# Normalising stacked attention: sums turned by VectorE in 32x32 blocks instead of by TensorE

**Trace summary.** One profiled execution on the slowest core, in us unless ns is written; L12 is line 12 of the kernel. 1 busy time (PEld: TensorE's weight loads), 2 busy tenths in 40 slices (PEclk: granted clock), 3 DMA queues, 4 the chain that ended last, 5 costly groups with the idle time before them and its releaser, 6 DMA issues. The chain is left out here.

```text
span 944.0 us, 13589 instructions
## 1 busy us (share of the span) xinstructions
PE 582.4 (62%) x5214; PEld 341.2 (36%) x5214; DVE 543.8 (58%) x1126; ACT 345.1 (37%) x560; POOL 143.3 (15%) x101
## 2 busy tenths in 40 slices
PE   4579976386380527725655628679963687368733
PEld 3247774254230414403333315443341244124412
DVE  2868835665578546488000246467762586667567
ACT  3034423264655224534222324633322143313423
POOL 2764401000012010000000000005620000400031
PEclk9889967557675665865555555769976577755665
DMA  9200002100000040000000130000003000400000
GB/s 369 122 1 0 1 0 78 62 5 2 1 0 0 5 134 4 3 0 1 1 1 2 36 104 4 3 0 1 0 5 127 10 3 7 134 2 3 2 0 23
DMA packets 20010, 29.62 MB, mean 31 GB/s; under 512 B 3758, under 2 KB 15470, under 8 KB 19438
## 3 DMA queue, kind: packets, MB, share of 16 engines
q1 hardware_dynamic: 13470, 20.93, 6.4%
q10 hardware_dynamic: 6480, 7.87, 2.5%
HBM read 11.56 MB, written 0.52 MB: 13 GB/s over the span
## 5 line engine op out<-in xcount | busy, mean ns | idle before, releaser
L926 DVE TENSOR_REDUCE row_max<-psum 128x8 f32<-128x1024 f32 x80 | 97.9, 1224 | 93.8 <-PE psum L690 93.8
L820 ACT ACTIVATE probsT<-psum 128x1024 f32<-128x1024 f32 x64 | 65.6, 1024 | 39.9 <-PE psum L716 39.5
L690 PE MATMUL psum<-scratch 48*128 48x128 bf16 x640 | 47.0, 295 | 43.2 <-DMA scratch<-scratch 22.3
L734 PE MATMUL psum<-probsT,values 128*18 128x128 f32 x1024 | 59.4, 373 | 6.5 <-DVE probsT L961 3.3
L1913 PE MATMUL psum<-normedT_padded,weights_L 128*128 128x512 f32 x128 | 61.6, 626 | 0.0
L1744 PE MATMUL psum<-scratch,weights_L 128*32 128x8 f32 x1016 | 37.7, 212 | 37.0 <-ACT scratch L1770 37.0
L891 POOL TENSOR_TENSOR scratch<-scratch 128x1024 bf16<-128x1024 f32 x5 | 10.6, 2120 | 321.9 <-ACT scratch L802 321.9
L690 PEld LDWEIGHTS psum<-scratch 48*128 48x128 bf16 x640 | 28.7, 127 | 78.5 <-issue 47.8
L1715 DVE TENSOR_TENSOR residual<-residual,psum 128x1024 f32<-128x1024 f32 x1 | 1.2, 1220 | 82.8 <-PE psum L1757 82.8
L716 PE MATMUL psum<-scratch 51*128 51x128 bf16 x640 | 45.1, 285 | 0.1
L1744 PEld LDWEIGHTS psum<-scratch,weights_L 128*32 128x32 f32 x1016 | 25.7, 141 | 53.4 <-ACT scratch L1770 50.3
(11 more groups left out here) (325 smaller groups left out, 1286.9 us busy)
## 6 DMA issues: line engine op xcount, KB each, us to landing
scratch<-scratch SPq DMA_DIRECT2D x30, 128.0 KB
scratch<-scratch ACTq DMA_DIRECT2D x30, 128.0 KB
scratch<-scratch SPq DMA_DIRECT2D x60, 64.0 KB
scratch<-scratch ACTq DMA_DIRECT2D x60, 64.0 KB
weights_L<-in_L SPq DMA_DIRECT2D x1, 2644.0 KB, 21.2
weights_L<-in_L SPq DMA_DIRECT2D x1, 2561.0 KB, 26.8
weights_L<-in_L SPq DMA_DIRECT2D x1, 2515.5 KB, 11.8
weights_L<-in_L SPq DMA_DIRECT2D x1, 1958.0 KB, 15.4
```

Of the source, the lines that this page charges most:

```text
L690: last = pe.matmul(by_batch(t)[:, i], tile_of(query_stack, t, HB * h + i, b), tile_of(key_stack, t, HB * h + i, b), start=alone, stop=alon ...
L734: last = pe.matmul(psum[LAT * i:LAT * i + 2 * (HD + 1), 6, h * T:(h + 1) * T], values[:, b, HB * h + i, (HD + 1) * t:(HD + 1) * (t + 2)], ...
L820: act.activation(flat(probsT[:, heads]), banks(2 + 2 * h, 2) if bias is None else flat(biased_scores[:, heads]), ACT.Exp, scale=scale if b ...
L926: vec.tensor_reduce(out, psum[:, 0:2, :].rearrange("p t (i k) -> p t i k", k=T), AXIS_X, ALU.max).then_inc(half_max, 1)
```

**Old kernel.**

| what | us |
|---|---|
| median of 3 runs | 948.4 (945.64 to 951.55) |
| the profiled execution, its span | 946.05, 944.0 |
| TensorE busy (matmuls) | 582.4 (62%) |
| VectorE busy | 543.8 (58%) |
| ScalarE busy | 345.1 (37%) |
| mean granted TensorE clock, share of full speed | 0.681 |

**Computes.**

```python
Q = (query @ Wq + bq).reshape(B, Tq, H, hd).transpose(0, 2, 1, 3)
...
attn = jnp.einsum('bhqd,bhkd->bhqk', Q, K) * scale
attn = attn + bias[None]
attn = jax.nn.softmax(attn, axis=-1)
out = jnp.einsum('bhqk,bhkd->bhqd', attn, V)
return out.transpose(0, 2, 1, 3).reshape(B, Tq, D) @ Wo + bo
```

**Modification.** In the five stacked attentions VectorE now reads the weighed values from PSUM itself and transposes them in 32x32 blocks into SBUF, inverts the sums, multiplies in two instructions into `scaled_sums`, and transposes the 128x128 result in 32x32 blocks again, so that `normed` holds features on partitions. `take_sums` and `turn_sums` go. The weighed values alternate between the banks 6 and 7 by batch, and so do the turned peaks. `turn_peaks(b + 1)` stands behind `turned(b, 0)`, where `turn_peaks(b + 2)` stood at the end of the step of batch b; `take_peaks(b + 1)` stands between the two exponentials of batch b instead of `take_peaks(b + 2)` behind them. A bank is no longer cleared at the start. The stage that follows multiplies `normed` by the output weights at once; after L2 the logarithm reads `normed`. The latent attention of L0 keeps the old path (`turned=False`). In the loops over batches below, the first is that of TensorE and the second that of ScalarE; `normalise` is VectorE's. The host orders the features of the value and output weights to fit the blocks.

```diff
 def weigh(b, h):
-    if h == 0 and b:
-        pe.wait_ge(sums_taken, done + b)
-    if b == 0 or h == 1:
-        pe.wait_ge(peaks_copied, done + min(b + 2 + h, B))
+    if h == 0 and b >= 2:
+        pe.wait_ge(sums_taken, done + b - 1)
+    if h == 0:
+        pe.wait_ge(peaks_copied, done + min(b + 2, B))
...
-                last = pe.matmul(psum[LAT * i:LAT * i + 2 * (HD + 1), 6, h * T:(h + 1) * T],
-                                 values[:, b, HB * h + i, (HD + 1) * t:(HD + 1) * (t + 2)],
+                last = pe.matmul(psum[LAT * i:LAT * i + 2 * (HD + 1), 6 + b % 2, h * T:(h + 1) * T],
+                                 values[:, b, 2 * i + h, (HD + 1) * t:(HD + 1) * (t + 2)],
                                  probsT[:, HH * h + HB * t + i], start=t == 0, stop=t == 1)
...
-def turn_sums(b):
-    pe.wait_ge(sums_taken, done + b + 1)
-    if b:
-        pe.wait_ge(results_made, done + b)
-    for h in range(2):
-        last = pe.transpose(by_batch(7)[:, h], small_sums[:, h], ident)
-    last.then_inc(sums_turned, 1)
...
 for b in range(B):
     more = b + 2 < B
     turned(b, 0)
+    if b and b + 1 < B:
+        turn_peaks(b + 1)
     if more:
         scores(b + 2, 0)
     if b:
         weigh(b - 1, 1)
     if more:
         scores(b + 2, 1)
     turned(b, 1)
-    if b:
-        turn_sums(b - 1)
     weigh(b, 0)
-    if more:
-        turn_peaks(b + 2)
 weigh(B - 1, 1)
-turn_sums(B - 1)
...
 for b in range(B):
     exponential(b, 0)
-    if b:
-        take_sums(b - 1)
+    if b and b + 1 < B:
+        take_peaks(b + 1)
     exponential(b, 1)
-    if b + 2 < B:
-        take_peaks(b + 2)
...
-take_sums(B - 1)
...
 def normalise(b):
-    sums = bank(7, 2 * T).rearrange("p (q c) -> p q c", c=LAT)
-    recs = row_rec[:].rearrange("p (q t) -> p q t", t=2)
-    vec.wait_ge(sums_turned, done + b + 1)
-    if b:
-        vec.wait_ge(results_made, done + b)
-    vec.reciprocal(recs, sums[:, :, HD:2 * HD + 2:HD + 1]).then_inc(sums_inverted, 1)
+    sums = flat(small_sums).rearrange("p (h k c) -> p h k c", h=2, c=LAT)
+    recs = row_rec[:].rearrange("p (h k t) -> p h k t", h=2, t=2)
+    scaled = scaled_sums.rearrange("p (k h t d) -> p h k t d", h=2, t=2, d=HD)
+    vec.wait_ge(half_summed, 2 * (done + b) + 2)
+    vec.transpose(flat(small_sums), bank(6 + b % 2, 2 * T)).then_inc(sums_taken, 1)
+    vec.wait_ge(sums_taken, done + b + 1)
+    vec.reciprocal(recs, sums[:, :, :, HD:2 * HD + 2:HD + 1]).then_inc(sums_inverted, 1)
     vec.wait_ge(sums_inverted, done + b + 1)
-    vec.tensor_tensor(
-        ctx_all[:, b].rearrange("p (q t d) -> p q t d", t=2, d=HD),
-        sums[:, :, 0:2 * HD + 2].rearrange("p q (t c) -> p q t c", t=2)[:, :, :, 0:HD],
-        recs.unsqueeze(3).broadcast_to([128, HH, 2, HD]), ALU.mult).then_inc(results_made, 1)
+    for h in range(2):
+        last = vec.tensor_tensor(
+            scaled[:, h], sums[:, h, :, 0:2 * HD + 2].rearrange("p k (t c) -> p k t c", t=2)[:, :, :, 0:HD],
+            recs[:, h].unsqueeze(3).broadcast_to([128, HB, 2, HD]), ALU.mult)
+    last.then_inc(sums_scaled, 1)
+    vec.wait_ge(sums_scaled, done + b + 1)
+    vec.transpose(ctx_all[:, b], scaled_sums).then_inc(results_made, 1)
...
 def out_tensor(pe):
...
     for h in range(2):
...
+        results = normed if turned and not gem else resultsT
         for i in range(HB):
-            last = pe.matmul(by_batch(2 + h)[:, i], resultsT[:, HB * h + i], output["here"]["wo"], start=True,
+            last = pe.matmul(by_batch(2 + h)[:, i], results[:, HB * h + i], output["here"]["wo"], start=True,
                              stop=True)
...
-    act.wait_ge(pe_done, P.after(f"ctxT{h}"))
-    act.activation(half(resultsT, h), by_batch(h), ACT.Ln, scale=2.0 ** LOG_LIFT).then_inc(
+    act.activation(half(resultsT, h), half(normed, h), ACT.Ln, scale=2.0 ** LOG_LIFT).then_inc(
```

More of the change, by code:

```diff
@@ L162, in build @@
         resultsT = scratch[:, 0]
-        qT, small_sums = scratch[:, 8, 0:GROUPS], scratch[:, 9, 0:2]
+        qT, small_sums, scaled_sums = scratch[:, 8, 0:GROUPS], scratch[:, 9, 0:2], scratch[:, 9, 2]
         psum = ctx.enter_context(nc.psum_tensor("psum", [128, 8, 512], F32))
@@ L177, in build @@
         (half_made, half_max, part_made, peaks_split, peaks_turned, peaks_copied, turned_made, turned_biased,
-         half_probs, half_kept, half_summed, sums_inverted, results_made, sums_taken, sums_turned, keys_stacked) = (
+         half_probs, half_kept, half_summed, sums_inverted, results_made, sums_taken, sums_scaled, keys_stacked) = (
             sem(x) for x in (
@@ L181, in build @@
                 "turned_biased", "half_probs", "half_kept", "half_summed", "sums_inverted", "results_made",
-                "sums_taken", "sums_turned", "keys_stacked"))
+                "sums_taken", "sums_scaled", "keys_stacked"))
         queries_stacked = [sem(f"queries_stacked{h}") for h in range(2)]
@@ L195, in plan @@
             if output["here"] is not None:
-                gem = output["here"]["gem"] is not None
-                pe = ["ctxT0", "ctxT1", "proj0", "proj1", *pe]
-                act = [*(["log0", "log1"] if gem else []), "ctx0", "ctx1", *act]
+                gem, turned = output["here"]["gem"] is not None, output["here"]["turned"]
+                pe = [*([] if turned else ["ctxT0", "ctxT1"]), "proj0", "proj1", *pe]
+                act = [*(["log0", "log1"] if gem else []), *(["ctx0", "ctx1"] if gem or not turned else []), *act]
                 vec = [*(["lifted0", "lifted1", "unshifted0", "unshifted1"] if gem else []), "added0", "added1", *vec]
@@ L223, in flat_all, with attention_out @@
             return ap.rearrange("p a b c -> p (a b c)")
-        def attention_out(wo, bias=None, gem=None):
-            output["next"] = {"wo": wo, "bias": bias, "gem": gem}
+        def attention_out(wo, bias=None, gem=None, turned=True):
+            output["next"] = {"wo": wo, "bias": bias, "gem": gem, "turned": turned}
         def out_tensor(pe):
@@ L233, in out_tensor @@
                 return
-            for h in range(2):
-                for i in range(HB):
-                    last = pe.transpose(by_batch(h)[:, i], normed[:, HB * h + i], ident)
-                last.then_inc(pe_done, P.step(f"ctxT{h}"))
-            for h in range(2):
[L239 to L243, removed]
-                    last = pe.matmul(by_batch(2 + h)[:, i], resultsT[:, HB * h + i], output["here"]["wo"], start=True,
+            gem, turned = output["here"]["gem"] is not None, output["here"]["turned"]
+            if not turned:
+                for h in range(2):
+                    for i in range(HB):
+                        last = pe.transpose(by_batch(h)[:, i], normed[:, HB * h + i], ident)
+                    last.then_inc(pe_done, P.step(f"ctxT{h}"))
+            for h in range(2):
+                if gem:
+                    pe.wait_ge(vec_done, V.after(f"unshifted{h}"))
+                elif not turned:
+                    pe.wait_ge(act_done, A.after(f"ctx{h}"))
+                results = normed if turned and not gem else resultsT
+                for i in range(HB):
+                    last = pe.matmul(by_batch(2 + h)[:, i], results[:, HB * h + i], output["here"]["wo"], start=True,
                                      stop=True)
@@ L250, in out_scalar @@
                 return
-            bias, gem = output["here"]["bias"], output["here"]["gem"]
+            bias, gem, turned = output["here"]["bias"], output["here"]["gem"], output["here"]["turned"]
             if gem is not None:
                 for h in range(2):
-                    act.wait_ge(pe_done, P.after(f"ctxT{h}"))
-                    act.activation(half(resultsT, h), by_batch(h), ACT.Ln, scale=2.0 ** LOG_LIFT).then_inc(
+                    act.activation(half(resultsT, h), half(normed, h), ACT.Ln, scale=2.0 ** LOG_LIFT).then_inc(
                         act_done, A.step(f"log{h}"))
-            for h in range(2):
-                if gem is not None:
+                for h in range(2):
                     act.wait_ge(vec_done, V.after(f"lifted{h}"))
@@ L262, in out_scalar @@
                         act_done, A.step(f"ctx{h}"))
[L263 to L269, removed]
+            elif not turned:
+                for h in range(2):
+                    act.wait_ge(pe_done, P.after(f"ctxT{h}"))
+                    act.activation(half(resultsT, h), by_batch(h), ACT.Identity, bias=bias).then_inc(
+                        act_done, A.step(f"ctx{h}"))
         def out_vector_gem(vec):
@@ L581, in stacked_attention @@
                       [*LN["act"], "qhigh0", "qhigh1", "qmid0", "qmid1", "khigh", "kmid"]),
-                 vec=([*LN["vec"], "krest", "qrest0", "qrest1", "qlow0", "qlow1", *made, "clear",
+                 vec=([*LN["vec"], "krest", "qrest0", "qrest1", "qlow0", "qlow1", *made,
                       *(["moved", "wabs", "p0", "p1", "p2", "p3", "p4", "wclip", "wrec", "pclip", "p", "pinv", "vclip",
```

(52 more changed lines are left out.)

6 lines of the change are left out of this document (removed).

**Effect.** The edit cost 1.1% of the run time.

| | median, us | executions |
|---|---|---|
| before | 947.81 (943.87 to 951.55) | 7 |
| after | 957.27 (952.37 to 960.62) | 7 |

The ratio is 1.0108, with a 95% interval from 1.0081 to 1.0134. The profiled execution of the kernel after has a span of 958.0 us.

What follows compares the result with a forecast made beforehand. VectorE was taken as full in L3 and as waiting for TensorE in L0 to L2. Loops plus 9, later peaks plus 5, given back 10: plus 4 us, forecast 952.5 us, range 939 to 964.

Steps and rivals of the forecast that it cites:

- The outcome given the highest chance, within 1%: Whole kernel: time within 1% of before, chance 0.57; faster by over 1% had 0.17, slower by over 1% 0.26.
- The prediction's way to the other side: Block transposes little over 0.2 us each: VectorE gains only 0.4 us, L0 to L2 shrink 0.4 us per batch, 940 us.
- VectorE gains 0.8 us per batch, hidden in L0 to L2, paid in L3: Loops: about 0.8 us more VectorE work per batch fills its wait in L0 to L2, about zero; added in full L3.
- About 11 less 2 us in the loops of L3: L3's two loops: 0.8 us over 7 batches each, 11 us, less some 2 us where the masked loop still waits.
- The peaks are copied 1.3 us later and hold the last batch up by 1 us, five times: Loop ends: peaks copied some 1.3 us later delay the last batch about 1 us, five times, plus 5 us.
- The last batches save 3 us of copying and turning: Last batches of the loops: another 3 us saved, as the copying and turning of sums go.
- 7 us given back before the output product: Last sums to output product: 3.1 us becomes about 1.6 us, some 7 us over four stages; after L2 hidden.

**Why the prediction was right, and where its terms were off.**

The direction and the range held: 957.27 us, 9.5 us more than before, where 4 us more and a range of 939 to 964 us had been forecast. The outcome given the highest chance, within 1%, was missed by a little; the interval of the measured ratio, 0.8 to 1.3% slower, reaches into it.

The main cause that the runs show is the one the prediction named. The change takes 0.69 us per batch off TensorE and 0.37 us off ScalarE, which did not end the batches of L3 cross, and gives VectorE 0.91 us, which does: a batch there went from 7.62 to 8.50 us. With the same VectorE instructions moved into the place where VectorE waits for scores, and nothing else changed, a batch of L3 cross took 7.13 us and the kernel 950.81 us, 6.5 us less. With TensorE's first scores put ahead of the turning of the peaks instead, L3 cross stayed at 8.50 us, so it is VectorE's order and not TensorE's that sets it. The prediction's way to the other side, block transposes of little over 0.2 us each, did not come: they took 0.44 and 0.31 us. Its terms, one by one:

- **VectorE gains 0.8 us per batch, hidden in L0 to L2, paid in L3.** It gained 0.91 us. The loops of L0 to L2 together changed by -0.2 us, as forecast. The kernel before with block transposes added to VectorE and nothing else changed ran 1.2% slower than before, its L3 cross batches 0.59 us longer by 0.6 us of added work.
- **About 11 less 2 us in the loops of L3.** From the first to the last maximum they lost 3.92 us (L3 self) and 3.85 us (L3 cross), 7.8 in all. The reckoning of 0.8 us over seven batches was too much, since the first batches have no normalise yet. That the sum came near is partly luck, because L3 self lost its time in another way. There a batch of before took 7.41 us while the granted clock was low (0.50) and 5.86 us once it stood at 1.00; the kernel after stayed at 7.37 us, at 0.57. With VectorE's work added to the kernel before and TensorE's queue left as it was, the clock did rise to 1.00, the late batches took 6.45 us, and the loop lost only 0.8 us. The forecast did not think of the clock.
- **The peaks are copied 1.3 us later and hold the last batch up by 1 us, five times.** Told by the release of the last scores, the delay is 0.4 us in L0, L1 and L2 each (5.9 us after the last maximum instead of 5.5) and 1.9 us in L3 cross (9.73 instead of 7.83), and in L3 self those scores wait for no DMA: some 3 us, not 5. Only in L3 cross is it the later copy; with the last batch's peaks put back, in a kernel of 951.47 us, that end fell by 1.8 us at the same clock. In L0 to L2 the copy came 0.4 us later, and putting it back did not move the last scores: there TensorE's turning of the peaks waits for VectorE's first block transpose to free the PSUM bank, 0.4 us beyond the split of the maxima, a wait that the prediction does not have.
- **The last batches save 3 us of copying and turning.** This step failed: no saving shows. The ends of the loops, from the last maximum to the end of the weighing, are 6.4 us longer, where plus 5 less 3 had been forecast. In L1 the copies and the turning were not in the way of the last scores, and behind these TensorE ran at the lower clock: the last weighings took 1.06 us for 16 products, 0.63 before (granted 0.50 over the whole end against 0.78).
- **7 us given back before the output product.** 6.6 us were: 1.3 us each in L0 and L1, 2 us in each L3 stage, nothing behind L2. The prediction's own rows, 3.1 less 1.6 us in four stages, make 6 us and not 7. With the old way to the output product put back the kernel took 962.69 us.

So 7.5 us in the loops, 6.4 us at their ends and 1.35 us behind the output products (1.0 of it in L0, and not in a second profile) stand against 6.6 us. How much of the 9.5 us is the clock cannot be told exactly: the differences at ends and in late L3 self were seen in profiles, two of each kernel, and no run set the clock by itself. Nor is it shown why the clock stayed low in the kernel after. It is not VectorE's added work, with which the kernel before still reached 1.00 in L3 self; putting TensorE's scores ahead of the turning of the peaks raised it there from 0.57 to 0.75, in a kernel that took 951.31 us.

**What to carry to other kernels.**

Moving work to an engine with idle time paid here only where it landed inside an idle stretch: the same 1.45 us of VectorE per batch left this kernel 1.1% slower when it stood behind the split of the maxima, and 0.7% faster when it stood in the wait between the two maxima, with TensorE's queue reordered to match. Before moving work, look up for each stage which engine closes its cycle and where exactly it waits; and when the moved work makes room, reorder the queues that feed it, since here either half of the reordering alone left the kernel slower than before. A step deferred by one iteration can be free in the loop and still be paid at its end: the later peaks were the better order in the loops (5.31 us per batch in L1 against 5.74 with all of them at their old places) and cost 1.8 us at the end of L3 cross. When two products come to share a buffer, list the new wait: here TensorE's turning of the peaks came to wait for VectorE's transpose. And look at the wait that really ends last: the row named the split of the maxima, which had ended 0.45 us before.

**What the runs showed of the hardware.**

- Independent VectorE instructions overlap in the trace: three 128x128 block transposes in a row, 0.28 us each, took 0.69 us in all, and two multiplies of 0.222 us took 0.36 us. Between dependent steps one such transpose took 0.31 us.
- The granted clock of TensorE followed the kernel: in the late batches of L3 self 1.00 before and 0.57 after, and 1.00 and 0.55 in a second profile of each. With VectorE's work added to the kernel before, and TensorE's queue as it was, it was 1.00 there too.
- From the copy of the peaks to the scores that read them through the DMA, 2.75 us passed before (388.14 to 390.89 at the end of L1) and 2.77 us after (392.14 to 394.91): a step of the pipeline that no compute engine shows as busy. For 1.44 us of it SyncE was issuing the two transfers.
